# Cross-attention and FFN on one core: the FFN's 2x2 blocks multiplied as seven Strassen products

## The edit

The inner dimension, the token tiles and the output blocks are taken in pairs, and each 2x2 block product is computed with seven products (`P1` to `P7`) of sums of blocks in place of eight. A step is one product of 128 tokens by 512 outputs over half of the inner dimension: 8 slices with three matmuls, 24 in all. There are 14 passes of 8 steps, 112 steps. The weight sums are accumulated in PSUM by chains of builds (`LINKS`, 112 in all, some with a one-hot of sign -1 or of two codes), read out by ACT (high part) and DVE (low part) at each link that has a target, and placed between the matmuls of a step. The token sums (four per tile pair, in 16 chunks) are formed during the first passes: ACT loads both tiles of a half of the inner dimension, POOL adds high and low parts, DVE forms the sums, ACT and DVE split them in high and low again, and ACT stores them to DRAM; later passes load them as operands. DVE reads the finished PSUM banks and keeps partial results in SBUF, ACT and POOL make bias and residual. Loops of the FFN stage are unrolled.

```diff
-W_TOP = 2.0 ** 14
+W_TOP = 2.0 ** 12
 ...
+        quarter = [r_big[:, i * 8 * 2 * NB:(i + 1) * 8 * 2 * NB] for i in range(6)]
+        w_slot = [w0[:, 0:8, :, :], w0[:, 8:16, :, :]] + [quarter[i].rearrange("p (k v n) -> p k v n", k=8, v=2)
+                                                          for i in (4, 5, 0)]
+        u_kept = [quarter[i].bitcast(F32).rearrange("p (g n) -> p g n", g=T // 2) for i in (2, 3)]
+        v_kept = quarter[1].bitcast(F32).rearrange("p (g n) -> p g n", g=T // 2)
+        s_raw = [quarter[i][:, 0:8 * NB] for i in range(2)]
+        s_sum = [quarter[i][:, 8 * NB:16 * NB].bitcast(F32).rearrange("p (j n) -> p j n", j=4) for i in range(2)]
+        ops = [r_ctx[:, i * NB * 2:(i + 1) * NB * 2].bitcast(F16) for i in range(4)] + [
+            r_xT[:, i * D:(i + 1) * D] for i in range(2)]
+        code = [r_x[:, 0:D].bitcast(U8)[:, i * 2 * NB:(i + 1) * 2 * NB] for i in range(8)]
 ...
+        PASSES = [(0, "P1", 0), (0, "P2", 1), (1, "P1", 2), (1, "P2", 3),
+                  (0, "P6", 0), (0, "P7", 2), (0, "P4", 1), (0, "P5", 4), (0, "P3", 3),
+                  (1, "P6", 0), (1, "P7", 1), (1, "P4", 2), (1, "P5", 3), (1, "P3", 4)]
+        NP = T // 2
+        NS = len(PASSES) * NP
 ...
+        def chain(n, k, parts):
+            for i, (half, cols, to, free) in enumerate(parts):
+                kb = half * 8 + k
+                link = Link(kb, [(ob, kb) for ob, sign in cols], to, free, i == 0, i == len(parts) - 1,
+                            4 + chains[0] % 4)
+                link.signs = [sign for ob, sign in cols]
+                link.k = k
+                link.u = len(UNITS)
+                link.before = len(EVICTS)
+                UNITS.append(link)
+                link.c = len(CODES)
+                for _ in cols:
+                    CODES.append(link)
+                if to is not None:
+                    EVICTS.append(link)
+                link.e = len(EVICTS)
+                LINKS[n].append(link)
+            link.chain = chains[0]
+            chains[0] += 1
+        for n in range(NS):
+            for k in range(8):
+                if n == 4 + k:
+                    chain(n, k, [(0, [(1, 1)], 2, 0)])
+                if n == 12 + k:
+                    chain(n, k, [(1, [(1, 1)], 3, 0)])
+                for s, base in ((0, 20), (1, 50)):
+                    if n == base + (k * 3 // 2 if s == 0 else k):
+                        chain(n, k, [(0, [(s + 2, -1), (s, 1)], None, 0),
+                                     (1, [(s + 2, 1)], 0, 8 if s == 0 else 40),
+                                     (1, [(s, -1)], 1 if s == 0 else 2, 16 if s == 0 else 48)])
+                for s, base in ((0, 32), (1, 64)):
+                    if n == base + k:
+                        chain(n, k, [(1, [(s + 2, 1)], 3 if s == 0 else 4, 32 if s == 0 else 64),
+                                     (0, [(s + 2, -1)], 2 if s == 0 else 1, 24 if s == 0 else 56)])
+                for s, base in ((0, 42), (1, 73)):
+                    if n == base + k:
+                        chain(n, k, [(0, [(s + 2, -1), (s, 1)], 4 if s == 0 else 3, 0 if s == 0 else 72)])
+        def bank_free(link):
+            earlier = [m for m in UNITS[:link.u] if m.bank == link.bank and m.to is not None]
+            return earlier[-1].e if earlier else 0
 ...
+        def chunk_at(n, phase):
+            i = n - CHUNK0 - phase
+            return i // 2 if i >= 0 and i % 2 == 0 and i // 2 < T else None
 ...
         @block.sync
 ...
+            def load_operand(n):
+                s, name, slot, p = step(n)
+                left = LEFT[name]
+                wait(sp, y_done, n - 5)
+                dst = ops[n % 6]
+                if left[0] == "x":
+                    src = xT_half[2 * p + left[1] + 1].rearrange("q (v h m) -> q v h m", v=2, h=2)[:, :, left[2], :]
+                    sp.dma_start(dst.rearrange("q (v m) -> q v m", v=2), src).then_inc(op_loaded[n % 6], 16)
+                else:
+                    sp.wait_ge(sums_stored[0], 32 * (p + 1))
+                    sp.wait_ge(sums_stored[1], 32 * (p + 1))
+                    sp.dma_start(dst, s_dram[p, left[1]]).then_inc(op_loaded[n % 6], 16)
+            def load_codes(link):
 ...
+            for n in range(NS):
+                if n + 5 < NS:
+                    load_operand(n + 5)
+                if 7 <= n + 3 < NS:
+                    for link in LINKS[n + 3]:
+                        load_codes(link)
+                if n - 2 in OUTPUT_OF:
+                    store_out(OUTPUT_OF[n - 2])
+                if n + 1 in OUTPUT_OF:
+                    load_xo(OUTPUT_OF[n + 1])
+            for n in (NS, NS + 1):
 ...
         @block.gpsimd
 ...
+            def whole(i):
+                d = i % 2
+                pool.wait_ge(raw_loaded[d], 32 * (i // 2 + 1))
+                raw = s_raw[d].rearrange("p (t v m) -> p t v m", t=2, v=2)
+                for t in range(2):
+                    nc.gpsimd.tensor_tensor(s_sum[d][:, 2 * t:2 * t + 2, :].rearrange("p j n -> p (j n)"),
+                                            raw[:, t, 0, :], raw[:, t, 1, :], ALU.add).then_inc(whole_ready, 1)
 ...
+            for n in range(NS + 1):
+                if n == 4:
+                    pool.wait_ge(soft_var, 1)
+                    nc.gpsimd.tensor_tensor(sm_col[2], sm_col[1], half_c[:, :], ALU.pow).then_inc(soft_rstd, 1)
+                if n == 5:
+                    pool.wait_ge(masks_part, 1)
+                    nc.gpsimd.partition_all_reduce(cmask[:, :], lnw_b[:, :], P,
+                                                   bass.bass_isa.ReduceOp.max).then_inc(masks_ready, 1)
+                if n in OUTPUT_OF:
+                    bias_xo(OUTPUT_OF[n])
+                if chunk_at(n, 0) is not None:
+                    whole(chunk_at(n, 0))
+                if n - 1 in OUTPUT_OF:
+                    add_out(OUTPUT_OF[n - 1])
 
 ...
         @block.scalar
 ...
+            def load_raw(i):
+                p, h, d = i // 2, i % 2, i % 2
+                wait(act, sums_stored[d], 32 * (i // 2))
+                for t in range(2):
+                    src = xT_half[2 * p + t + 1].rearrange("q (v k m) -> q v k m", v=2, k=2)
+                    act.dma_start(s_raw[d].rearrange("q (t v k m) -> q t v k m", t=2, v=2, k=2)[:, t],
+                                  src[:, :, :, h * NB:(h + 1) * NB]).then_inc(raw_loaded[d], 16)
+            def sums_to_hi(i):
+                act.wait_ge(sum_step, 4 * i + 4)
+                nc.scalar.activation(s_raw[i % 2][:, 0:4 * NB], s_sum[i % 2].rearrange("p j n -> p (j n)"),
+                                     ACT.Copy).then_inc(sums_hi, 1)
+            def store_sums(i):
+                p, h, d = i // 2, i % 2, i % 2
+                act.wait_ge(sums_lo, i + 1)
+                for v in range(2):
+                    act.dma_start(s_dram[p].rearrange("j q (v m) -> q v j m", v=2)[:, v, :, h * NB:(h + 1) * NB],
+                                  s_raw[d].rearrange("q (v j m) -> q v j m", v=2, j=4)[:, v]).then_inc(sums_stored[d], 16)
+            def keep_p1(n):
+                s, name, slot, p = step(n)
+                act.wait_ge(y_done, n + 1)
+                nc.scalar.activation(u_kept[s][:, p, :], ps[:, n % 4, :], ACT.Copy).then_inc(p1_kept, 1)
+            def drain_w_hi(link):
+                act.wait_ge(link_built, link.u + 1)
+                wait(act, y_done, link.free)
+                if link.to == 4 and link.free == 0:
+                    act.wait_ge(sums_lo, T)
+                    act.wait_ge(sums_stored[0], 32 * T // 2)
+                nc.scalar.activation(w_slot[link.to][:, link.k, 0, :], ps[:, link.bank, :], ACT.Copy).then_inc(w_hi, 1)
 ...
+            for n in range(NS + 1):
+                if n > 0 and step(n - 1)[1] == "P1":
+                    keep_p1(n - 1)
+                if n == 8:
+                    act.wait_ge(bias_masked, 1)
+                if n in OUTPUT_OF:
+                    bias_of(OUTPUT_OF[n])
+                if n == 4:
+                    act.wait_ge(soft_shifted, 1)
+                    nc.scalar.activation(sm[0], sm[1], ACT.Exp).then_inc(soft_exp, 1)
+                i = chunk_at(n, 1)
+                if i is not None and i + 1 < T:
+                    load_raw(i + 1)
+                if n < NS:
+                    for link in LINKS[n]:
+                        if link.to is not None:
+                            drain_w_hi(link)
+                if i is not None:
+                    sums_to_hi(i)
+                if chunk_at(n, 2) is not None:
+                    store_sums(chunk_at(n, 2))
 
 ...
         @block.tensor
 ...
-            def y_block(xin, w, bank, before_k=None):
-
-                for k in range(KT):
-                    if before_k is not None:
-                        before_k(k)
-                    pe.matmul(ps[:, bank, :], xin[:, 0, k, :], w(k, 0), start=(k == 0), stop=False)
```

(190 more changed lines are left out.)

274 lines of the change are left out of this document (115 added, 159 removed).

## What the kernel has to compute

```python
def _L0_ffn_ref(x, codebooks, bias, ln_weight, codes, centroids):
    x2 = x.reshape(-1, shape[-1])                  # 2048 tokens x 2048
    cw = _expand(centroids, codebooks)
    dots = x2 @ cw.T
    ...
    soft = jax.nn.softmax(dots, axis=-1)
    m = soft > THRESH
    qmask = jnp.any(m, axis=-1)                    # one per token
    cmask = jnp.any(m, axis=0)
    kmask = jnp.repeat(cmask, CLS)                 # one per output
    W = _expand(codes, codebooks)                  # 2048 x 2048, from 32 codebooks
    y = x2 @ W.T + bias
    y = y * (qmask[:, None] & kmask[None, :]).astype(y.dtype)
    return y.reshape(*shape[:-1], OUT_F)

x = x + _L0_xattn_ref(_layernorm(x, axis=-1), ctx_4096, ...)
x = x + _L0_ffn_ref(_layernorm(x, axis=-1), codebooks, bias, ln_weight, codes, centroids)
```

## The kernel as it stood

| | |
|---|---|
| time, median of 3 runs | 1070.44 us (1066.8 to 1070.79) |
| the profiled execution: its span | 1066.5 us |
| PE busy | 993.0 us, 93% |
| DVE busy | 446.2 us, 42% |
| ACT busy | 238.2 us, 22% |
| GpSimd (POOL) busy | 54.1 us, 5% |
| HBM read and written | 111.56 MB and 50.40 MB, 152 GB/s over the span |
| matmuls of `y_block` | 3072 |
| weight builds between them | 48 |

### Its profile

One profiled execution on the slowest core, in us unless ns is written; L12 is line 12 of the kernel. 1 busy time (PEld: TensorE's weight loads), 2 busy tenths in 40 slices (PEclk: granted clock), 3 DMA queues, 4 the chain that ended last, 5 costly groups with the idle time before them and its releaser, 6 DMA issues.

```text
span 1066.5 us, 13534 instructions
## 1 busy us (share of the span) xinstructions
PE 993.0 (93%) x5312; PEld 457.4 (43%) x5312; DVE 446.2 (42%) x694; ACT 238.2 (22%) x242; POOL 54.1 (5%) x159
## 2 busy tenths in 40 slices
PE   0558999888999998999999999999999999999998
PEld 0214454444555543333344444444444444444443
DVE  2997786786765473344312121212212121221212
ACT  1774444574454223333310000000000000000000
POOL 1011101221111010000000000000000000000000
PEclk9969999999999999999999999999999999999999
DMA  8997878736548254444453222122222212222200
GB/s 246 335 321 232 309 272 298 252 125 230 199 159 285 98 212 173 157 157 158 157 153 134 99 88 89 44 84 98 88 98 90 91 40 84 98 88 98 93 25 30
DMA packets 42891, 162.35 MB, mean 152 GB/s; under 512 B 4944, under 2 KB 6224, under 8 KB 36432
## 3 DMA queue, kind: packets, MB, share of 16 engines
q1 hardware_dynamic: 42864, 161.98, 44.4%
HBM read 111.56 MB, written 50.40 MB: 152 GB/s over the span
## 4 chain that ended last, share of the span: by engine, by line
PE 74%; DVE 10%; DMA 8%; issue 5%; ACT 1%; SPq 1%; POOL 1%; DVEq 0%; ACTq 0%; POOLq 0%
PE ps L796 20%; PE ps L798 20%; PE ps L797 20%; PE ps L666 9%; DMA r_ctx<-in_ctx 5%; PE ps L721 3%; DVE r_x L890 2%; DVE r_big L880 2%; PE ps L650 1%; DVE stats L893 1%; DVE r_xT L902 1%; ACT r_big L551 1%; DMA r_x<-in_L_ffn_codebooks 1%; DMA x2T_spill<-r_xT 1%; DMA r_ctx<-x2T_spill 1%
## 5 line engine op out<-in xcount | busy, mean ns | idle before, releaser
L796 PE MATMUL ps<-r_big,r_ctx 128*128 128x512 f16 x768 | 291.1, 379 | 0.0
L797 PE MATMUL ps<-r_big,r_ctx 128*128 128x512 f16 x768 | 291.1, 379 | 0.0
L798 PE MATMUL ps<-r_big,r_ctx 128*128 128x512 f16 x768 | 291.1, 379 | 0.0
L666 PE MATMUL ps<-r_big,r_q1T 128*128 128x512 f16 x1024 | 237.2, 384 | 5.5 <-ACT r_big L551 3.8
L1085 DVE SCALAR_TENSOR_TENSOR r_x<-ps,sv,r_x 128x512 f32<-128x512 f32 x64 | 48.0, 750 | 415.7 <-PE ps L798 412.8
L666 PEld LDWEIGHTS ps<-r_big,r_q1T 128*128 128x128 f16 x1024 | 98.4, 99 | 119.6 <-issue 7.6
L797 PEld LDWEIGHTS ps<-r_big,r_ctx 128*128 128x128 f16 x768 | 75.1, 98 | 90.7
L796 PEld LDWEIGHTS ps<-r_big,r_ctx 128*128 128x128 f16 x768 | 75.1, 98 | 90.6
L798 PEld LDWEIGHTS ps<-r_big,r_ctx 128*128 128x128 f16 x768 | 75.1, 98 | 90.6
L796 PE MATMUL ps<-w,r_ctx 128*128 128x512 f16 x256 | 98.2, 383 | 4.1 <-DMA r_ctx<-x2T_spill 4.1
L797 PE MATMUL ps<-w,r_ctx 128*128 128x512 f16 x256 | 97.5, 381 | 0.0
(11 more groups left out here) (102 smaller groups left out, 573.5 us busy)
## 6 DMA issues: line engine op xcount, KB each, us to landing
r_ctx<-x2T_spill SPq DMA_DIRECT2D x32, 1024.0 KB, 6.0
r_ctx<-in_ctx SPq DMA_DIRECT2D x24, 1024.0 KB, 9.2
r_x<-in_x SPq DMA_DIRECT2D x32, 512.0 KB, 4.8
x_spill<-r_x SPq DMA_DIRECT2D x32, 512.0 KB, 5.4
x2T_spill<-r_xT SPq DMA_DIRECT2D x16, 1024.0 KB, 6.5
out<-r_x SPq DMA_DIRECT2D x64, 256.0 KB, 2.6
r_x<-x_spill SPq DMA_DIRECT2D x16, 768.0 KB, 5.1
r_xT<-in_ctx SPq DMA_DIRECT2D x4, 1024.0 KB, 8.8
```

The lines of the kernel that those rows point to most:

```text
L666: return pe.matmul(ps[:, n, :], lhs[:, k, :, e], q2[:, k, e, n * NB:(n + 1) * NB], start=(k == 0 and e == 0), stop=(k == KP - 1 and e == 1))
L796: pe.matmul(ps[:, bank, :], xin[:, 0, k, :], w(k, 0), start=(k == 0), stop=False)
L797: pe.matmul(ps[:, bank, :], xin[:, 0, k, :], w(k, 1), start=False, stop=False)
L798: mm = pe.matmul(ps[:, bank, :], xin[:, 1, k, :], w(k, 0), start=False, stop=(k == KT - 1))
```

## Expected

The prediction took TensorE to bound the changed stage: 1070.4 us, less 41.5 us of TensorE's own work, plus 22 us for chunk lag and masks, gives about 1051 us. It predicted 1052 us, range 1030 to 1086 us.

## Measured

New time over old: 1.071, so slower.

The changed kernel takes 1144.97 us (median of 4 runs, 1141.6 to 1148.55), the kernel before on the same chip 1068.62 us (1063.49 to 1070.79): the ratio is 1.071, with a 95% interval of 1.0667 to 1.0752. The forecast was 1052 us, with 1086 us as the upper end of the range; the kernel became 76 us slower instead of 17 us faster.

What follows compares the result with a forecast made beforehand.

Steps and rivals of the forecast that it cites:

- TensorE's own work, 41 to 42 us less: FFN stage: 384 fewer matmuls take 83 us off TensorE, 64 more builds add 41 us; net 41 to 42 us less.
- The gain is kept from step 40 on: Steps after the token sums are formed: DVE has time to spare, so the gain is kept.
- The cost of a chunk, 23 to 26 us by its parts: First 40 steps: load, POOL adds, DVE operations, ACT high part, DVE low part and store take 23 to 26 us.
- The chunk's sum divided by two: First 40 steps: two buffers give 11.5 to 13 us per chunk against TensorE's 11.6 us; about 10 us lag.
- 12 us near step 5: Near step 5: masks, a dozen DVE operations with two handovers, stand ahead of the next one-hot; 12 us lost.
- The strongest way to end slower, 1095 us: First 40 steps: POOL's adds and small transfers twice as slow, 16 to 17 us a chunk, some 75 us lost.

## Review

### Why the prediction was wrong

The main cause of the slowdown is the forming of the token sums in the first 40 of the 112 steps. With all of it left out, and TensorE's matmuls, the weight builds and the outputs kept, the kernel took 1038.5 us, 33 us less than the kernel before; with it the kernel took 1145.0 us. Those 106 us turn a gain into a loss of 76 us. (A step is 24 matmuls of TensorE. The sums are formed in 16 chunks, one for every two steps: ACT loads, POOL adds, DVE forms the sums, ACT splits off the high part and DVE the low part, ACT stores; there are two buffers.)

- **TensorE's own work, 41 to 42 us less: right.** 384 matmuls fewer at 0.2155 us and 64 weight builds more at 0.645 us give this. The gain measured without the sums is 33 us, and in that run TensorE waited 10.7 us for weight drains (the reading out of a finished weight sum) between the links of the chains, which I hadn't counted. The late steps run at 5.18 us, 24 x 0.2155.
- **The gain is kept from step 40 on: nearly right.** The reads of steps 39 and 111 lie 421 us apart (720.25 and 1141.22 us); 72 matmul steps and 56 builds are 408.5 us. Of the 12 us between them 9.3 are the same kind of wait, TensorE for a drain of DVE between two links (in 780 to 860 us).
- **The cost of a chunk, 23 to 26 us by its parts: about right where nothing disturbs them, too low where it does.** POOL's two adds took 4.2 to 5.1 us (counted as three to five), DVE's four operations 2.9 us undisturbed (counted 2.8) and 5.8 us beside POOL's work, ACT's high part 1.9, DVE's low part 2.3 to 4.2. Load and store go in two halves each; a half of the load took 6.7 us at the median and up to 13.6, a half of the store 4.6 and up to 16.6. From 367 us to the read of step 39 DVE was busy for 246 us, against 132 us without the sums; 16 chunks at 2.9 and 2.3 us make 83 of these 114 us, and about 31 are operations that took longer.
- **The chunk's sum divided by two, "with two buffers 11.5 to 13 us per chunk", so about 10 us lost: this step failed.** Dividing by two takes for granted that a chunk's stages overlap with those of the next one, and that nothing waits between them. DVE began chunk 0 at 386.34 us and chunk 15 at 672.70 us, 19.1 us per chunk, against 11.6 us of TensorE's own work in two steps; the lag is 15 x 7.5 = 112 us, and the whole loss is of that size. By the chain of waits the stages overlap little because each engine takes the chunk at one fixed place of its program, among other work that waits for the others. POOL's next add stands behind a bias row that ACT makes only after its high part, which stands behind DVE's sums, which stand behind POOL's add: 16.96 us from one turn to the next where no transfer is on the chain. About 6 of these 16.96 us are operations of POOL and DVE that take longer beside each other: at the shortest durations in the trace (high part 1.9, bias row 0.6, POOL's add of it 1.3, its two adds of high and low parts 4.2, DVE's sums 2.9 us) the same turn would be about 11 us, an estimate, which TensorE's two steps would just cover. In other stretches ACT stands before the load until the last store from the same buffer has landed, 16.6 us in one case, and the weight drains behind it stand too. No run changed the order of the work or the number of buffers alone, so this ring of waits is read from the trace and not shown by a run of its own.
- **That no single stage set the pace is shown by leaving them out one at a time.** Measured against the kernel before on the same chip, leaving out the transfers took 32 us off the loss, POOL's adds 27 us, DVE's sums and low parts 47 us: 106 us in all, of 109 us by the same measure (76.4 us above the kernel before to 32.7 below it). If the stages ran beside each other with one of them the slowest throughout, taking out another would have brought nothing; so they come largely in series, or different ones pace different stretches, which these runs don't tell apart. Transfers and POOL's adds out together brought 69 us, 10 more than the two alone, so a part of each does hide behind the other. How much of each single figure is the engine's time and how much is traffic or port sharing that goes with it, these runs don't separate.
- **12 us near step 5, put down to the masks, a dozen DVE operations ahead of a one-hot: right in size (13.6 us) by luck, wrong in cause.** Without the sums the wait there was 2.8 us. With them the masks began 13.7 us later (389.79 against 376.05 us), since the sums of the first chunk stand ahead of them in DVE's program and wait for a load and POOL's add.
- **Not counted: the clock.** From 367 us to the read of step 39 the changed kernel idles 82 us more than the one without sums (90 against 8 us); for the other 24 of the 106 us it is busy longer. About 4 of them are, by the count, 18 more matmuls that fall into this window; the other 20 are the same work at a lower clock. The granted clock was 0.82 to 0.94 in these windows against 0.96 to 1.00 without the sums. In 396 to 410 us it was 0.68, with TensorE busy for 1.28 us of these 14 us. Weight loads that follow each other at 0.22 us at full clock come at 0.43 us here, which is the lower level, 1.2 of 2.4 GHz (timeline of the changed kernel, start us, us):

```profile
540.41 0.15 PEld L1012 LDWEIGHTS ps<-r_big,r_ctx 128*128 128x128 f16 x1 [0.28 <-issue]
540.83 0.15 PEld L1012 LDWEIGHTS ps<-r_big,r_ctx 128*128 128x128 f16 x1 [0.28 <-issue]
541.26 0.15 PEld L1012 LDWEIGHTS ps<-r_big,r_ctx 128*128 128x128 f16 x1 [0.28 <-issue]
```

  The Trainium skill, "TensorE: Matmul & The Clock Gate", part 1, says that the engine's clock is halved when it has been idle and restored when it is busy again; this trace agrees, with 0.68 in the idle stretch and 1.00 from 700 us on.
- **The strongest way to end slower, 1095 us: too mild, and its sum was wrong.** It took POOL's adds and the transfers to be twice as slow as counted and gave 16 to 17 us per chunk, 75 us lost over 16 chunks. The forecast's own terms, doubled, give 19 to 21 us per chunk, and even 75 us lost in place of 10 would make 1116 us, not 1095. The measured 19.1 us lies there, but by another way: POOL's adds took what was counted and the transfers too at the median; single halves of a transfer took 13.6 and 16.6 us, and the rest is handing over and DVE and POOL slowing each other.

### What to carry to other kernels

A side pipeline that goes over several engines, each with a fixed program, need not run at the sum of its stages divided by the number of its buffers. Look for the ring: where does the first engine's next turn wait, through program order, for the last engine's present one? If such a ring exists, count the sum of all that lies on it per turn, other work included (here a bias row), with the durations that the engines have beside each other, and look at what else (here one-hots and weight drains that TensorE waits for) stands behind it in the same programs. And a saving of matmuls is worth what it saves only while TensorE stays fed: the gaps cost a second time through the clock, here about 20 us on top of 82.

### What the runs showed of the hardware

In this kernel DVE operations with two tensors in SBUF are slowed when POOL adds at the same time, and those that read one of the two from PSUM are not. Timeline rows of POOL and then of DVE in the changed kernel:

```profile
437.79 5.10 POOL L614 TENSOR_TENSOR r_big<-r_big 128x1024 f32<-128x1024 f16 x2
```

```profile
438.30 0.68 DVE L1301 TENSOR_TENSOR r_x<-ps,r_big 128x512 f32<-128x512 f32 x1
439.01 1.90 DVE L1323 SCALAR_TENSOR_TENSOR r_x<-r_x,tokw,cmask 128x512 f32<-128x512 f32 x1
...
449.68 0.75 DVE L1323 SCALAR_TENSOR_TENSOR r_x<-r_x,tokw,cmask 128x512 f32<-128x512 f32 x1
```

While POOL adds, the operation on PSUM takes its usual 0.68 us and the one on SBUF 1.90 us; with POOL idle that takes 0.75 us. All 16 operations of the first line (L1301) and all 64 of the same kind in the weight drains to `r_big` (L1270) take 0.68 to 0.69 us, whatever POOL does. One-hots, which read one tensor from SBUF, go from 0.74 to as much as 2.61 us. The adds and subtracts of the sums went from 0.70 to 1.65 and 1.75 us in the same way, and POOL's own add of 128x1024 from 2.1 to about 2.6 us. The Trainium skill, "Advanced Engine Details and Errata", section "VectorE Performance Modes", says that the second SBUF port of VectorE is shared with GpSimd, so that GpSimd's and two-port Vector instructions block each other. The trace agrees that POOL and DVE slow each other; the operations shown here are float32 ones that read two tensors.
